# Seven widths of gate and up, and no second token tile for small experts, in a routed feed-forward kernel

## What was changed

The fact that the engines read is now the number of rows itself (`USED`, clamped to 1 to 384) and no longer a count of half tiles; the comparisons and the sum that made the count are gone. Gate and up work on one of seven widths, chosen by a tree of conditions, in one pass over the weights. For experts of up to 128 rows, the second tile is neither turned nor multiplied back (the engines behind still read its place). SyncE and GpSimd loop over 8 experts instead of 16; TensorE, ScalarE and VectorE still over 16. Blank rows are written one expert ahead of the loads instead of five, with 8 semaphores instead of 16.

```diff
-UN = 16
+UN = 8
 UL = 16
-LOOPS = E // UL - 1
-AHEAD = 5
-SIZES = [n * H for n in range(1, CAP // H + 1)]
+ULD = 8
+AHEAD = 1
+WIDTHS = [128, 160, 192, 224, 256, 320, CAP]
...
-            get, start = notes(sp, 0)
+            get, start = notes(sp, 0, ULD)
...
-            all_steps(sp, step, 0)
+            all_steps(sp, step, 0, ULD)
...
-            all_steps(pool, step, 0)
+            all_steps(pool, step, 0, ULD)
...
-                    for i, n in enumerate(SIZES[:-1]):
-                        v.tensor_scalar(more[:, i, :], bank[6][:, 0:E], n + 0.5, None, ALU.is_ge)
...
-                v.reduce_sum(facts[:, SIZE, :], more[:, :, :].rearrange("p i e -> p e i"), AX.X).then_inc(s_flags, 1)
+            v.tensor_scalar(facts[:, USED, :], unused[:, :], 1.0, None, ALU.max).then_inc(s_flags, 1)
...
-                with pe.If(size > 3):
+                with pe.If(used > P):
+                    with pe.If(used > 2 * P):
+                        for c in range(DC):
+                            turn(c, 2)
+                    with pe.Else():
+                        pe.sem_inc(s_tick, 1)
                     for c in range(DC):
-                        turn(c, 2)
-                with pe.Else():
-                    pe.sem_inc(s_tick, 1)
-                for c in range(DC):
-                    turn(c, 0)
-                    turn(c, 1).then_inc(s_xp, 1)
+                        turn(c, 0)
+                        turn(c, 1).then_inc(s_xp, 1)
+                with pe.Else():
+                    for c in range(DC):
+                        turn(c, 0).then_inc(s_xp, 1)
...
-                with pe.If(size > 3):
-                    gate_up(2 * P, CAP, False)
-                with pe.Else():
-                    pe.sem_inc(s_tick, 1)
-                with pe.If(size > 2):
-                    gate_up(0, 2 * P, True)
-                with pe.Else():
-                    gate_up(0, P + H, True)
+                def gate_up(n):
+                    for o, w, m in ((2, g_first, FR), (4, rest, CU + FT), (3, u_first, FR)):
+                        for c in range(DC):
+                            ins = mm(bank[o][0:m, 0:n], w(b, c), xgT[u % UE][:, c, 0:n], start=c == 0, stop=c == DC - 1)
+                        ins.then_inc(s_gu, 1)
+
+                def by_widths(widths):
+
+                    if len(widths) == 1:
+                        gate_up(widths[0])
+                        return
+                    mid = len(widths) // 2
+                    with pe.If(used > widths[mid - 1]):
+                        by_widths(widths[mid:])
+                    with pe.Else():
+                        by_widths(widths[:mid])
+
+                by_widths(WIDTHS)
...
-                tile(0).then_inc(s_dp, 1)
-                with pe.If(size > 3):
-                    tile(2)
+                with pe.If(used > P):
+                    tile(0).then_inc(s_dp, 1)
+                    with pe.If(used > 2 * P):
+                        tile(2)
+                    with pe.Else():
+                        pe.sem_inc(s_tick, 1)
+                    tile(1).then_inc(s_dp, 1)
                 with pe.Else():
-                    pe.sem_inc(s_tick, 1)
-                tile(1).then_inc(s_dp, 1)
+                    tile(0).then_inc(s_dp, 2)
```

More of the change, by code:

```diff
@@ L53 @@
 UL = 16
-LOOPS = E // UL - 1
-AHEAD = 5
-SIZES = [n * H for n in range(1, CAP // H + 1)]
-SIZE, UNUSED, LANDED = range(3)
+ULD = 8
+AHEAD = 1
+USED, UNUSED, LANDED = range(3)
 READ = 4
+WIDTHS = [128, 160, 192, 224, 256, 320, CAP]
 assert TJ * P == CAP and G * GT == N
@@ L178, in program @@
         last_wait = sb("last_wait", [P, 2], I32)
-        more = sb("more", [P, len(SIZES) - 1, E])
         sids = sb("sids", [P, SR, TJ], I32)
@@ L291, in program, with by_pieces @@
         s_out = sem("output_stored")
-        def by_pieces(eng, size, work, done):
-            with eng.If(size > 1):
+        def by_pieces(eng, used, work, done):
+            with eng.If(used > P):
                 work(0, P)
-                with eng.If(size > 2):
+                with eng.If(used > P + H):
                     work(1, P)
-                    with eng.If(size > 3):
-                        with eng.If(size > 4):
+                    with eng.If(used > 2 * P):
+                        with eng.If(used > 2 * P + H):
                             work(2, P)
@@ L309, in by_pieces @@
             with eng.Else():
-                with eng.If(size > 0):
+                with eng.If(used > H):
                     work(0, P)
@@ L314, in by_pieces, with notes @@
                 eng.sem_inc(done or s_tick, 32)
-        def notes(eng, shift=1):
+        def notes(eng, shift=1, ul=UL):
             known = {}
@@ L324, in get, with all_steps @@
                         facts[0:1, what, bass.ds(e - lead, READ)], engines=[eng.engine],
-                        skip_runtime_bounds_check_because="a count of conditions, or a row number clamped to the table by the minimum with CAP")[1]
+                        skip_runtime_bounds_check_because="a count of rows clamped to 1 to CAP, or a row number clamped to the table by the minimum with CAP")[1]
                 return known[what, u - lead][lead]
             def start(e, u):
-                if u == (LOOPS * UL + shift if isinstance(e, int) else shift):
+                if u == ((E // ul - 1) * ul + shift if isinstance(e, int) else shift):
                     known.clear()
             return get, start
-        def all_steps(eng, step, shift=1):
+        def all_steps(eng, step, shift=1, ul=UL):
             for e in range(shift):
                 step(e, e, first=True)
[L339 to L342, removed]
+            loops = E // ul - 1
+            with eng.Fori(0, loops) as i:
+                for u in range(shift, ul + shift):
+                    step(i * ul + u, u)
+            for e in range(loops * ul + shift, E):
                 step(e, e)
@@ L415, in load @@
                     sp.dma_start(xg[0:rows, u % UE, j, :], slots_d[bass.ds(e * SPACED + j * P, rows), :]).then_inc(s_xg[u % UE], 16)
-                size = get(SIZE, e, u)
+                used = get(USED, e, u)
                 sp.wait_ge(s_unused[u % UN], (16 // UN) * (e - u % UN + UN))
                 sp.sem_inc(s_tick, 1)
-                by_pieces(sp, size, load, s_xg[u % UE])
+                by_pieces(sp, used, load, s_xg[u % UE])
             def rows_free(e):
@@ L506, in _ @@
             pool.wait_ge(s_flags, 3)
-            get, start = notes(pool, 0)
+            get, start = notes(pool, 0, ULD)
             def scatters(e, u):
@@ L520, in scatter @@
                                             yo[u % UE][0:rows, j, :], None, compute_op=ALU.add).then_inc(s_acc[u % 2], 16)
-                size, landed = get(SIZE, e, u), pool.value_load(facts[0:1, LANDED, bass.ds(e, 1)], min_val=16, max_val=16 * (TJ * E + TJ))
+                used, landed = get(USED, e, u), pool.value_load(facts[0:1, LANDED, bass.ds(e, 1)], min_val=16, max_val=16 * (TJ * E + TJ))
                 pool.wait_ge(s_acc[u % 2], landed)
@@ L526, in scatters @@
                 pool.sem_inc(s_tick, 1)
-                by_pieces(pool, size, scatter, None)
+                by_pieces(pool, used, scatter, None)
             def step(e, u):
@@ L807, in _ @@
             dve.wait_ge(s_fl, 1)
-            with nc.allow_low_precision(reason="counts up to 5 are exact"):
-                v.reduce_sum(facts[:, SIZE, :], more[:, :, :].rearrange("p i e -> p e i"), AX.X).then_inc(s_flags, 1)
+            v.tensor_scalar(facts[:, USED, :], unused[:, :], 1.0, None, ALU.max).then_inc(s_flags, 1)
             v.tensor_tensor(facts[:, UNUSED, :], unused[:, :], e_off[:, :], ALU.add).then_inc(s_flags, 1)
-            flink(v.tensor_tensor(tiles_f[:, :], more[:, SIZES.index(P), :], more[:, SIZES.index(2 * P), :], ALU.add))
+            v.tensor_scalar(fl[:, :], unused[:, :], P + 0.5, None, ALU.is_ge)
+            flink(v.tensor_scalar(tiles_f[:, :], unused[:, :], 2 * P + 0.5, None, ALU.is_ge))
+            flink(v.tensor_tensor(tiles_f[:, :], tiles_f[:, :], fl[:, :], ALU.add))
             flink(v.tensor_scalar(tiles_f[:, :], tiles_f[:, :], 1.0, None, ALU.add))
```

## What the kernel has to compute

```python
scores = softmax(x @ gate_w.T); topk_w, topk_idx = top_k(scores, 6)     # N = 2048 tokens, E = 64 experts
topk_w = topk_w / (topk_w.sum(-1, keepdims=True) + 1e-20)
buf = zeros(E, C, D).at[se, pos_c].add(x[st])                           # rows sorted by expert, C = 384, D = 256
g = einsum('ecd,efd->ecf', buf, w_gate)                                 # F = 176
u = einsum('ecd,efd->ecf', buf, w_up)
eo = einsum('ecf,edf->ecd', silu(g) * u, w_down)
y = zeros_like(x).at[st].add(eo[se, pos_c] * weight)
return y + shared_swiglu(x)                                             # a dense branch over all tokens
```

## Where the time went without the edit

| | before |
|---|---|
| time, median of 3 runs | 677.9 us |
| the profiled execution, its own time | 679.8 us |
| its span in the trace | 678.1 us |
| TensorE matmul, busy | 531.9 us (78%) |
| VectorE, ScalarE, GpSimd, busy | 303.8, 188.3, 300.8 us |
| chain that ended last: TensorE | 72% |
| mean granted TensorE clock | 0.908 |
| DMA, mean over the span | 176 GB/s |

### Its profile

How to read it: one execution, slowest core, us unless ns; L and a number is a source line. 1 busy time by engine, 2 the same in 40 slices (tenths; PEclk the granted TensorE clock), 3 DMA queues, 4 the chain that set the end, 5 groups by cost and what they waited for, 6 DMA issues and landing times.

```text
span 678.1 us, 11465 instructions
## 1 busy us (share of the span) xinstructions
PE 531.9 (78%) x2669; PEld 396.4 (58%) x2670; DVE 303.8 (45%) x809; ACT 188.3 (28%) x398; POOL 300.8 (44%) x251
## 2 busy tenths in 40 slices
PE   0898970596069748769799996999989999999940
PEld 0435340334033415425699995898869898998930
DVE  8526341542164616012444453555526555554515
ACT  0121110121012200011334453455425444454410
POOL 6010047105700763720037675556635655576650
PEclk9999895698579987969999999999979999999985
DMA  7819665307441222330379999799969998998759
GB/s 211 262 46 380 207 214 172 123 0 234 150 160 55 102 107 70 129 103 0 94 170 202 221 239 213 170 245 233 245 134 237 233 242 206 236 243 196 152 100 315
DMA packets 87766, 119.50 MB, mean 176 GB/s; under 512 B 12480, under 2 KB 73648, under 8 KB 87664
## 3 DMA queue, kind: packets, MB, share of 16 engines
q1 hardware_dynamic: 53152, 52.03, 25.7%
q0 software_dynamic: 22032, 32.85, 23.5%
q10 hardware_dynamic: 12480, 33.43, 16.4%
HBM read 78.88 MB, written 39.39 MB: 174 GB/s over the span
## 4 chain that ended last, share of the span: by engine, by line
PE 72%; another core or an unknown queue 12%; DVE 6%; issue 5%; DMA 2%; ACT 1%; SPq 1%; POOLq 0%; POOL 0%; DVEq 0%
PE bank L1079 24%; PE bank L1109 9%; PE bank L1110 9%; PE bank L1020 5%; PE bank L1055 4%; PE bank L941 4%; PE bank L891 4%; PE bank L1032 4%; PE bank L908 3%; PE bank L962 2%; DVE sil L667 1%; DMA cw<-acc 1%; PE bank L917 1%; DMA acc<-OH,sids 1%
## 5 line engine op out<-in xcount | busy, mean ns | idle before, releaser
L502 POOL DMA_INDIRECT slot_rows<-ctok,sli x96 | 94.1, 980 | 148.5 <-DVE sli L699 120.5
L519 POOL DMA_INDIRECT acc<-sil,sids x64 | 97.4, 1522 | 108.6 <-ACT sil L609 87.0
L519 POOL DMA_INDIRECT acc<-OH,sids x63 | 95.8, 1521 | 62.5 <-ACT OH L609 35.9
L1079 PE MATMUL bank<-xgT,wb 128*128 128x192 f32 (+5 forms) x456 | 89.3, 349 | 10.5 <-issue 8.8
L1079 PEld LDWEIGHTS bank<-xgT,wb 128*128 128x128 f32 (+1 forms) x456 | 75.0, 192 | 17.8 <-issue 12.0
L1110 PE MATMUL bank<-wt,hh 128*128 128x256 f32 x276 | 82.1, 379 | 0.0
L855 DVE TENSOR_TENSOR hh<-sg,bank 48x384 f32<-48x384 f32 x64 | 35.6, 556 | 75.8 <-ACT sg L596 54.1
L908 PE MATMUL bank<-h0T,W1s 128*128 128x512 f32 x32 | 21.3, 826 | 58.5 <-DVE h0T L631 58.5
L1110 PEld LDWEIGHTS bank<-wt,hh 128*128 128x128 f32 x276 | 52.6, 191 | 7.2
L1020 PE MATMUL bank<-cTs,sgus 128*128 128x512 f32 (+1 forms) x96 | 48.2, 648 | 9.2 <-issue 9.2
L594 ACT ACTIVATE sg<-bank 128x384 f32<-128x384 f32 x64 | 31.4, 491 | 65.1 <-PE bank L1079 48.5
(11 more groups left out here) (178 smaller groups left out, 745.6 us busy)
## 6 DMA issues: line engine op xcount, KB each, us to landing
cw<-in_cW SPq DMA_DIRECT2D x64, 256.0 KB
wb<-in_wblk ACTq DMA_DIRECT2D x30, 496.0 KB
cw<-slot_rows SPq DMA_DIRECT2D x94, 136.0 KB
h0T<-in_wblk ACTq DMA_DIRECT2D x15, 496.0 KB
hT<-in_wblk ACTq DMA_DIRECT2D x15, 496.0 KB
acc<-zrow POOLq DMA_DIRECT2D x2, 2432.0 KB
slot_rows<-blank SPq DMA_DIRECT2D x64, 68.0 KB
cw<-acc SPq DMA_DIRECT2D x8, 512.0 KB, 6.4
```

What stands on the lines that cost most here:

```text
L502: pool.indirect_dma_start(slots_d, bass.IndirectOffsetOnAxis(sli[:, g % 2, k, t:t + 1], 0), ctok[:, g % 2, t, :], None, bounds_check=SLOTS ...
L519: pool.indirect_dma_start(acc[u % 2], bass.IndirectOffsetOnAxis(sids[0:rows, u % SR, j:j + 1], 0), yo[u % UE][0:rows, j, :], None, compute ...
L1079: ins = mm(bank[o][0:m, lo:hi], w(b, c), xgT[u % UE][:, c, lo:hi], start=c == 0, stop=c == DC - 1)
```

## Timing with the edit

Run time went up by 0.86%.

The changed kernel takes 687.17 us (median of 35 runs, 679.88 to 694.08) against 679.99 us before (35 runs, 676.74 to 684.81). The ratio is 1.0086, with a 95% interval from 1.0065 to 1.0107. All ratios here compare fast runs alone (runs over 1.5% above a kernel's fastest are left out, 7 of the changed kernel's), so this one is smaller than that of the two medians. The execution profiled after is one of the quicker ones: 682.52 us, with a span of 680.8 us.

What follows compares the result with a forecast made beforehand. TensorE was taken to bound the expert stage; savings of 20, 6 and 5 us make 31 us, the DMA engines take back a third, leaving 21 to 22 us of gain: 656 us, 8 times in 10 between 640 and 688.

Steps and rivals of the forecast that it cites:

- The count of the saving: Expert stage, TensorE's path: narrower gate and up and skipped second tiles save 31 us together.
- 11 experts of up to 128 rows: Gate and up, down and transposes on TensorE: each such expert saves 1.8 us, 20 us for all 11.
- 10 large ones: Experts with over 256 rows: each saves 0.3 to 0.8 us, 6 us together.
- some 20 of the rest: Other experts, at 160 or 224 columns: each saves a quarter of a microsecond, 5 us together.
- the sum: Expert stage: 31 us saved on TensorE, less a third for DMA work, leaves 21 to 22 us of gain, 656 us.
- a share back to the DMA engines: Expert stage: DMA work stays, with a share near 1.00, and takes back a third of the 31 us.
- The opening claim: Expert stage: TensorE bounds it, busy 39.96 of 40 us from 440 to 480 us, packed without gaps at the conditions.
- The rival: TensorE's expert code, twice as long with far jumps: 11 stops of 5.32 us, less 31, end at 705 us; chance 0.28.
- The rival's second part: GpSimd: shorter loops, with more turns, push the same way, towards slower; no size of its own given.

## Looking back

### Why the prediction was wrong

- **The cause: the tree of seven widths makes TensorE wait for its own instructions and decisions.** A kernel that does only the work of three widths took 666.6 us with a tree of three leaves and 685.8 us with the tree of seven: 19 us for the same matmuls. The trace of the changed kernel shows two kinds of pause. One is a stop for code: TensorE's sequencer stands at a branch, or ahead of the load after it, until 1.3 to 1.5 us after a block of 16,384 bytes of instructions has landed (12.5 us of idle time in 10 pauses, none in the kernel before). The other is a short gap in which the sequencer is still at its conditions, for most of it with the hidden rows there (9.6 of 13.5 us in 24 pauses, 1.6 us in 4 before), and too few passes are left to cover it. Of the 19 us, 8.7 us lie in pauses of the first kind by the trace; no experiment took the two apart.
- **What the tree by itself does not account for.** About 37 us were given back in all: 31 us saved, and 6 us on top. With three widths 1 us was. The seven leaves alone add 19 us. The rest, about 16 us, comes with the narrow widths behind the same tree, which take 18.8 us of passes away and gain almost nothing. The trace shows more pauses of both kinds there, and less queued work to cover a decision (median 0.81 us, 0.95 us with the work of three widths). That shorter work covers less fits this, but no experiment tested it by itself.
- **The count of the saving was right.** The forecast was 31 us of TensorE's passes: 11 experts of up to 128 rows, 10 large ones, some 20 of the rest. With each pass priced at its median interval in the trace, passes fell from 305.4 to 274.2 us, 31.2 us. The parts come near too: 18.8 us for the small experts (20 forecast), 5.6 us for the large ones (6), 6.8 us for 21 others (5). At 320 columns gate and up take 3.23 us where 3.92 us stood before; the two experts at 384 columns save nothing, where 0.3 us was the least forecast.
- **The step that failed: the sum had no term for the tree, and gave a share back to the DMA engines instead.** The prediction saw TensorE's work packed without gaps at the conditions, put the cost of more conditions and longer code at nothing in its sum, let the full DMA engines take a third of the 31 us, and expected 656 us. The kernel took 687.2 us, ratio 1.0086: all 31 us were given back, and 6 more, in TensorE's pauses. The DMA engines were not what took them: with three widths the kernel paid out 11 of the 12 us that it saved, with a DMA share of 0.99 and TensorE busy for 39.59 of 40 us in the same 40 us: a full share was no limit there.
- **The opening claim was half right.** That TensorE bounds the expert stage and that its work is packed without gaps at the conditions was so in the trace (1.6 us of pauses outside the loop's turns), but the prediction read it as conditions being free. In 31 of the 64 experts before, the first weight load of gate and up stood within 0.08 us of the last branch: the decision was just covered. One more condition with nothing in it made the kernel before 15 us slower (692.5 us, ratio 1.0227), though TensorE did the same work. A free condition and one that is just hidden look alike on the page.
- **The rival had the mechanism, with other sizes.** The way to the other side that the prediction named, with a chance of 0.28, was longer code with far jumps, priced as 11 stops of 5.32 us that end at 705 us. That the stops with TensorE idle were about as many (10) is luck, since one expert in six was a guess; they were 1.25 us long on average, and the 5 us ones stayed at the loop's two turns (8.4 us before, 9.4 us after). The short pauses at decisions were not in it. That the median lies just inside the range, whose upper end is 688 us, is luck as well: the sum behind 656 us went the wrong way.
- **The rival's second part did not show.** It said that shorter loops on GpSimd push the same way. With SyncE's and GpSimd's loops and the lead of the blank rows put back, the kernel took 681.5 us, ratio 1.0057 (1.0025 to 1.0090): its interval overlaps that of the whole change, and it is far from 656 us.

### What to carry to other kernels

Code on the engine that sets the time is not free because it is skipped: eight blocks of gate and up per expert that never run, with the one condition that skips them, cost 73 us here (750.6 against 677.6 us). Before adding cases, look where the engine decides (after which wait, with how many microseconds of queued work to cover it) and count the instruction queue's packets; both were on this trace. A few coarse cases kept their gain (three widths and the skipped tile: 11 us of 12), while seven took it back; test the tree by itself, with the work held the same.

### What the runs showed of the hardware that was not expected

- A branch that met missing code stood for 3.13 us in the pause shown of the kernel with eight blocks, where 0.07 to 0.2 us is usual, and TensorE's sequencer resumed 1.3 to 1.5 us after a block had landed in all 21 stops of over 0.5 us of the changed kernel's expert stage; a block's packet took 0.9 to 2.1 us. What set the moment at which a block was asked for is not shown.
- One never-true condition and one semaphore increment cost 0.24 us per expert on TensorE (692.5 us, ratio 1.0227). The branch records last about 0.07 or 0.2 us each; the rest is spacing and the increment. The Trainium skill gives about 108 ns for a compare-and-branch ("Advanced Engine Details and Errata", section "Control Flow Timing"); the records here do not agree, with a median of 0.21 us at the tree's branches.
- The cost of dead code was far from proportional: about 10 us for the first four blocks and 48 us for the next four, with 67 and 91 fetches against 43, and 4 and 26 stops of over 0.5 us that end on a landing. The length of the code and the distance of the jumps grew together in all runs and were not told apart.
- The float32 passes of gate and up cost nearly in proportion to their columns: 0.111 us at 128, 0.216 us at 256 and 0.323 us at 384 (median interval in the changed kernel). 384 columns at once took 3.91 us, 256 and then 128 took 3.92 us; joining them into one width gained nothing.
